# Experts' products in plain float32 instead of high and low parts, and two jobs' result stores moved ahead of row stores

## What was changed

Weights, rows and Silu outputs stay in float32, and each product is one float32 matmul. The splits on ScalarE, VectorE and GpSimd go; VectorE copies the turned rows. The pairs of weights in DRAM go: the up weights are loaded from the input, and the down weights from a copy that eight DMAs lay out during the first eight batches. `send_result(0)` and `send_result(1)` move ahead of the last eight row stores on GpSimd.

```diff
-            def load_piece(n): ...
-            def store_piece(n): ...
             for b in range(B):
                 for n in range(PAIRS):
-                    if n == 4:
-                        if b > 0:
-                            store_piece(b - 1)
-                        load_piece(b)
+                    if n == 4 and b < EXP:
+                        sp.dma_start(down_d[b].rearrange("p (k e) -> p k e", k=HK),
+                                     w2[b].rearrange("(k p) e -> p k e", p=128)).then_inc(laid_out, 16)
...
-                sp.dma_start(wUp[:, j % DEEP, :, :].bitcast(FP),
-                             pairs_d[bass.ds(e, 1), 0].rearrange("a p s h -> p (a s) h")).then_inc(up_in[j % DEEP], 16)
+                sp.dma_start(wUp[:, j % DEEP, :], w1[bass.ds(e, 1), :, :].rearrange("a p h -> p (a h)"))\
+                    .then_inc(up_in[j % DEEP], 16)
...
-                split_piece(b)
...
             send(B - 4)
             send(B - 3)
+            send_result(0)
             fill_rows(B - 1)
+            send_result(1)
             send(B - 2)
             send(B - 1)
-            for j in range(JOBS):
+            for j in range(2, JOBS):
                 send_result(j)
...
-            def split_x(j):
-                act.wait_ge(x_turned, j + 1)
-                past(act, up, HK * (j - 1))
-                act.activation(xH[:, j % 2, :], psX[:, 0:ET], ACT.Copy).then_inc(x_high, 1)
...
-            def split_f(j, k):
-                act.wait_ge(silu, HK * j + k + 1)
-                if k == 0:
-                    past(act, down, j - 1)
-                act.activation(FH[:, j % 2, k, :], F[:, j % 2, k, :], ACT.Copy).then_inc(high, 1)
...
-                pe.matmul(out, wUp[:, j % DEEP, 0, at], xH[:, par, :], start=True, stop=False)
-                pe.matmul(out, wUp[:, j % DEEP, 0, at], xL[:, par, :], start=False, stop=False)
-                pe.matmul(out, wUp[:, j % DEEP, 1, at], xH[:, par, :], start=False, stop=True).then_inc(up, 1)
+                pe.matmul(psH[:, k % 2, 0:ET], wUp[:, j % DEEP, 128 * k:128 * k + 128], xT[:, j % 2, :],
+                          start=True, stop=True).then_inc(up, 1)
...
-                pe.wait_ge(low, HK * j + k + 1)
-                par, at = j % 2, slice(128 * k, 128 * k + 128)
-                out = psE[:, 0:ET]
-                pe.matmul(out, wDown[:, j % DEEP, 0, at], FH[:, par, k, :], start=(k == 0), stop=False)
-                pe.matmul(out, wDown[:, j % DEEP, 0, at], FL[:, par, k, :], start=False, stop=False)
-                mm = pe.matmul(out, wDown[:, j % DEEP, 1, at], FH[:, par, k, :], start=False, stop=(k == HK - 1))
+                pe.wait_ge(silu, HK * j + k + 1)
+                mm = pe.matmul(psE[:, 0:ET], wDown[:, j % DEEP, 128 * k:128 * k + 128], F[:, j % 2, k, :],
+                               start=(k == 0), stop=(k == HK - 1))
...
-            def split_x(j):
-                dve.wait_ge(x_high, j + 1)
+            def take_x(j):
+                dve.wait_ge(x_turned, j + 1)
                 past(dve, up, HK * (j - 1))
+                dve.tensor_copy(xT[:, j % 2, :], psX[:, 0:ET]).then_inc(x_ready, 1)
                 dve.tensor_copy(row_u[:, j, :], x[:, j % DEEP, :, E:ROW].rearrange("p k a -> p (k a)"))\
                     .then_inc(rows_known, 1)
-                dve.tensor_tensor(xL[:, j % 2, :], psX[:, 0:ET], xH[:, j % 2, :].bitcast(FP), ALU.subtract)\
-                    .then_inc(x_low, 1)
-
-            def split_f(j, k):
-                dve.wait_ge(high, HK * j + k + 1)
-                if k == 0:
-                    past(dve, down, j - 1)
-                dve.tensor_tensor(FL[:, j % 2, k, :], F[:, j % 2, k, :], FH[:, j % 2, k, :].bitcast(FP), ALU.subtract)\
-                    .then_inc(low, 1)
```

More of the change, by code:

```diff
@@ L162, in program @@
                  (b2T[:], b2.rearrange("x p -> p x"))]
-        pairs_d = nc.dram_tensor("pairs_d", (EXP, 2, 128, 2, HID), FP, kind="Internal").ap()
+        down_d = nc.dram_tensor("down_d", (EXP, 128, HID), FP, kind="Internal").ap()
         block = ctx.enter_context(nc.Block(no_gpsimd_drain=True))
@@ L170, in program @@
         attention(nc, block, sm, planned, x_v, X, ident, modT, mv, rstd, Wq, bq, Wk, bk, Wv, bv, Wo, bo, rel, c, wmod,
-                  ahead, rw1_s, rb1T, rw2_s, rb2T, w1, w2, pairs_d, rows, slot_u, earlier, ones,
+                  ahead, rw1_s, rb1T, rw2_s, rb2T, w1, w2, down_d, rows, slot_u, earlier, ones,
                   slots_d, sent, p2, firstrow, expert, fill, filled, b1T, b2T, out_v)
@@ L243, in attention @@
         yT = t("yT", [128, S])
-        raw = t("raw", [128, HID])
-        pair = t("pair", [128, 2, HID], FR)
-        one = t("one", [128, HID])
         stats2 = t("stats2", [128, 2, 6])
@@ L309, in attention @@
         with ExitStack() as weight_tiles:
-            wUp = weight_tiles.enter_context(nc.sbuf_tensor("wUp", [128, DEEP, 2, HID], FR))
-            wDown = weight_tiles.enter_context(nc.sbuf_tensor("wDown", [128, DEEP, 2, HID], FR))
+            wUp = weight_tiles.enter_context(nc.sbuf_tensor("wUp", [128, DEEP, HID], FP))
+            wDown = weight_tiles.enter_context(nc.sbuf_tensor("wDown", [128, DEEP, HID], FP))
         y1 = t("y1", [128, TT, E])
@@ L314, in attention @@
         x = t("x", [128, DEEP, EK, ROW])
-        xH = t("xH", [128, 2, ET], FR)
-        xL = t("xL", [128, 2, ET], FR)
+        xT = t("xT", [128, 2, ET])
         F = t("F", [128, 2, HK, ET])
         yE = t("yE", [128, 2, ET])
-        FH = t("FH", [128, 2, HK, ET], FR)
-        FL = t("FL", [128, 2, HK, ET], FR)
         y = t("y", [128, HELD, EK, E])
@@ L358, in attention @@
             sm("ctx_done"))
-        raw_in, one_done, pair_high, pair_done, pair_out = (
-            sm("raw_in"), sm("one_done"), sm("pair_high"), sm("pair_done"), sm("pair_out"))
+        laid_out = sm("laid_out")
         m_full, m_dve, m_act, x_full, x_dve, x_act = (
@@ L377, in attention @@
         down_in = [sm(f"down_in{k}") for k in range(DEEP)]
[L378 to L381, removed]
+        x_turned, x_ready, rows_known = sm("x_turned"), sm("x_ready"), sm("rows_known")
+        up, silu, down, y_biased, y_turned, y_rows = (
+            sm("up"), sm("silu"), sm("down"), sm("y_biased"), sm("y_turned"), sm("y_rows"))
         def of_tile(engine, j):
@@ L463, in _ @@
             read(B - 1, PAIRS - 1)
-            store_piece(B - 1)
             sp.wait_ge(ahead_in, 16 * len(ahead))
-            sp.wait_ge(pair_out, 16 * B)
+            sp.wait_ge(laid_out, 16 * EXP)
             def load_x(j):
@@ L483, in load_down @@
                 past(sp, down, j + 1 - DEEP)
-                sp.dma_start(wDown[:, j % DEEP, :, :].bitcast(FP),
-                             pairs_d[bass.ds(e, 1), 1].rearrange("a p s h -> p (a s) h")).then_inc(down_in[j % DEEP], 16)
+                sp.dma_start(wDown[:, j % DEEP, :], down_d[bass.ds(e, 1), :, :].rearrange("a p h -> p (a h)"))\
+                    .then_inc(down_in[j % DEEP], 16)
             sp.wait_ge(planned, 1)
@@ L561, in normalise @@
                 pool.tensor_tensor(nrm[:], nrm[:], rep(rstd[:, at], 2, E), ALU.mult).then_inc(nrm_done, 1)
[L563 to L569, removed]
             for i in range(4):
@@ L575, in _ @@
                 pool.memset(tile[:], 0.0).then_inc(pads_zero, 1)
-            then(pool.memset(one[:], 1.0))
             pool.memset(power[:], -0.5)
@@ L818, in unit @@
                 act.wait_ge(up, HK * j + k + 1)
-                past(act, low, HK * (j - 2) + k + 1)
+                if k == 0:
+                    past(act, down, j - 1)
                 act.activation(F[:, j % 2, k, :], psH[:, k % 2, 0:ET], ACT.Silu,
@@ L832, in weighted_part @@
                 if c == 0:
-                    act.wait_ge(x_low, JOBS)
+                    act.wait_ge(x_ready, JOBS)
                 past(act, summed, c - 1)
@@ L848, in part @@
                     unit(j, k, which[j])
[L849 to L854, removed]
                 elif k == HK + 1 and j >= 2:
@@ L869, in _ @@
             sums(B - 1)
-            split_x(0)
             act.wait_ge(m_full, M_FULL["y", B - 1])
@@ L1105, in turn_x @@
                 pe.wait_ge(x_in[j % DEEP], arrivals(j))
-                past(pe, x_high, j)
-                past(pe, x_low, j)
+                past(pe, x_ready, j)
                 past(pe, pt_done, 2 * STEPS if j == 0 else 0)
@@ L1124, in go_up @@
                     pe.wait_ge(up_in[j % DEEP], arrivals(j))
-                    pe.wait_ge(x_low, j + 1)
+                    pe.wait_ge(x_ready, j + 1)
                 past(pe, silu, HK * j + k - 1)
                 past(pe, max_done, 4 * STEPS if (j, k) == (0, 0) else 0)
-                par, at = j % 2, slice(128 * k, 128 * k + 128)
-                out = psH[:, k % 2, 0:ET]
-                pe.matmul(out, wUp[:, j % DEEP, 0, at], xH[:, par, :], start=True, stop=False)
-                pe.matmul(out, wUp[:, j % DEEP, 0, at], xL[:, par, :], start=False, stop=False)
```

(7 more changed lines are left out.)

## What the kernel has to compute

```python
h = layernorm(x) * (1 + ca) + sa                 # x: (16, 256, 128)
x = x + ga * attention(h)                        # 16 heads of 8, relative positions
h = layernorm(x) * (1 + cb) + sb

logits = silu(h @ rw1 + rb1) @ rw2 + rb2         # router, 8 experts
k_logits, k_index = top_k(logits, 2)
k_prob = softmax(k_logits)
out = 0
for e in range(8):
    we = sum(where(k_index == e, k_prob, 0))     # per token
    out += we * (silu(h @ w1[e] + b1[e]) @ w2[e] + b2[e])   # 128 -> 512 -> 128
x = x + gb * out
```

## Baseline

| | us |
|---|---|
| median of 3 runs | 757.22 (754.64 to 760.11) |
| the profiled execution's own time | 753.1 |
| its span | 751.3 |
| TensorE takes up the jobs again after its longest gap | 593.64 |
| busy in the stretch 660 to 680 us: TensorE, ScalarE, VectorE, GpSimd | 20.00, 17.71, 12.83, 12.12 |
| the same at 582 to 586 us | 0.00, 0.00, 0.00, 3.08 |
| GpSimd's splitting of weights, 32 instructions of 1.27 to 1.52 us each, from 49.8 us to about 514 us | about 41 in all |

### One profiled run, no edit

One profiled execution on the slowest core, in us unless ns is written; L12 is line 12 of the kernel. 1 busy time (PEld: TensorE's weight loads), 2 busy tenths in 40 slices (PEclk: granted clock), 3 DMA queues, 4 the chain that ended last, 5 costly groups with the idle time before them and its releaser, 6 DMA issues. The chain is left out here.

```text
span 751.3 us, 17826 instructions
## 1 busy us (share of the span) xinstructions
PE 606.6 (81%) x4964; PEld 452.5 (60%) x4964; DVE 567.8 (76%) x1974; ACT 577.0 (77%) x1712; POOL 476.1 (63%) x585
## 2 busy tenths in 40 slices
PE   6577799899888897798988889876786399999940
PEld 4355466566565564565656556544576399999940
DVE  6799798899799798887969878775576266666627
ACT  4178799889898797887979769796753389888824
POOL 2673585585787876868658696653455456555655
PEclk9789899999999999999989999898998699999975
DMA  5999789778797796877869768681955599889318
GB/s 155 314 240 276 218 255 280 242 236 265 223 277 241 210 279 214 249 222 218 259 190 277 227 207 259 187 259 46 302 162 175 158 290 283 277 272 283 107 57 279
DMA packets 183286, 172.25 MB, mean 229 GB/s; under 512 B 18115, under 2 KB 167396, under 8 KB 183190
## 3 DMA queue, kind: packets, MB, share of 16 engines
q1 hardware_dynamic: 177926, 162.54, 71.5%
q0 software_dynamic: 4832, 8.44, 3.2%
q10 hardware_dynamic: 432, 0.14, 0.1%
HBM read 97.94 MB, written 74.63 MB: 230 GB/s over the span
## 5 line engine op out<-in xcount | busy, mean ns | idle before, releaser
L750 ACT ACTIVATE P<-NS,nmax 128x256 f32<-128x256 f32 x512 | 254.3, 504 | 45.6 <-DVE nmax L1393 40.8
L1393 DVE CUSTOM_DVE_ANT_0 NS<-psS,bias 128x256 f32<-128x256 f32 x512 | 185.1, 416 | 4.5 <-issue 2.0
L1348 DVE COPY stage<-psDist 128x768 f32<-128x768 f32 x125 | 118.1, 945 | 59.7 <-issue 22.9
L1033 PE MATMUL psT<-ident,P 128*128 128x128 f32 x1024 | 141.3, 282 | 11.9 <-ACT PT L761 11.1
L761 ACT ACTIVATE PT<-psT 128x512 f32<-128x512 f32 x256 | 136.9, 586 | 12.3 <-remote 12.3
L1033 PEld LDWEIGHTS psT<-ident,P 128*128 128x128 f32 x1024 | 120.3, 146 | 34.7 <-ACT P L750 17.3
L652 POOL DMA_INDIRECT results_d<-y,row_u x87 | 86.8, 998 | 61.3 <-ACT y L814 39.6
L750 ACT ACTIVATION_READ_ACCUMULATOR P<-NS,nmax 128x1 f32 x512 | 100.1, 195 | 0.0
L820 ACT ACTIVATE F<-psS,b1T 128x384 f32<-128x384 f32 x116 | 65.8, 582 | 43.8 <-PE psS L1132 23.0
L1015 PE MATMUL psS<-Kst,Qst 32*128 32x256 f32 x512 | 67.0, 341 | 39.3 <-DVE nmax L1393 34.7
L1537 DVE TENSOR_TENSOR FL<-F,FH 128x384 fp32r<-128x384 f32 x116 | 61.5, 553 | 35.9 <-issue 24.4
(11 more groups left out here) (268 smaller groups left out, 1300.1 us busy)
## 6 DMA issues: line engine op xcount, KB each, us to landing
dist_d<-stage SPq DMA_DIRECT2D x128, 384.0 KB, 3.4
bias<-dist_d SPq DMA_DIRECT2D x256, 192.0 KB, 3.3
wUp<-pairs_d SPq DMA_DIRECT2D x29, 512.0 KB
wDown<-pairs_d SPq DMA_DIRECT2D x29, 512.0 KB
pairs_d<-pair SPq DMA_DIRECT2D x16, 512.0 KB, 4.3
x<-slots_d SPq DMA_DIRECT2D x29, 193.5 KB
raw<-in_L_ffn_w_dram SPq DMA_DIRECT2D x16, 256.0 KB, 4.5
y<-results_d SPq DMA_DIRECT2D x16, 256.0 KB, 5.2
```

What stands on the lines that cost most here:

```text
L750: act.activation(P[:, p % 2, h, q, :], NS[:, p % 2, h, q, :], ACT.Exp, scale=-1.0, bias=nmax[:, p % 2, k:k + 1], accum_out=lsum[:, b % 2, ...
L1033: mm = pe.transpose(psT[:, h, S * k + 128 * q:S * k + 128 * q + 128], P[:, p % 2, h, q, 128 * k:128 * k + 128], ident[:])
L1348: dve.tensor_copy(stage[:, p % STAGES, :, :, :], bank[:, :, 0:2 * RW].rearrange("p h (q c) -> p h q c", q=2)).then_inc(dist_out, 1)
L1393: dve.tensor_tensor_reduce(NS[:, p % 2, h, q, :], psS[:, h, S * q:S * q + S], bias[:, p, h, q, :], 1.0, 3e38, ALU.add, ALU.min, nmax[:, p ...
```

## Measured

Slower: a run takes 1.4% more time than it did.

The changed kernel takes 767.25 us (median of 10 runs, 760.66 to 776.51); the kernel before took 755.98 us (10 runs, 749.20 to 760.11) beside it. The ratio is 1.0143, 95% interval 1.0094 to 1.0193: slower by 1.4%, some 11 us. Two of the ten runs of the changed kernel, 776.51 and 776.14 us, were slow ones, and the ratio leaves them out. The profiled executions' spans are 751.3 and 764.8 us.

A forecast was written before the change was run, and what follows sets the result against it. TensorE was taken to bound the kernel where the change acts; plus 24, plus 1, minus 6, minus 2 and minus 2 made plus 15 us together. Forecast 771 us, 8 times in 10 between 759 and 782.

The forecast's parts named there:

- The product's price: TensorE, experts' jobs: a float32 product of 384 columns costs an estimated 0.645 us, eight per job 5.16 us against about 4.15.
- Some 24 jobs at 1.0 us more, plus 24 us: TensorE's full stretch, 593.6 to about 714 us: job period rises by 1.0 to about 6.0 us, plus 24 us.
- The gap: ScalarE's 16.0 us idle before 593.0 us, taken as caused by GpSimd's run of stores, which ends some 6 us earlier.
- Plus 1 for the first jobs: Five jobs before the full stretch, sharing TensorE with the router: dearer products and shorter chains about cancel, plus 1 us.
- minus 6 for the gap: ScalarE's idle time before 593.0 us: two jobs' six stores move largely into GpSimd's idle time, minus 6 us.
- GpSimd's splittings and half the weight traffic gone, minus 2 with the attention part: Attention part: GpSimd's 16 splittings and half the weight traffic are off the path, minus 2 us.
- The last job's chain loses its splits, minus 2: End of the kernel: the last job's chain no longer contains splits, minus 2 us.
- The rival: The gap vanishes altogether, first jobs' chains and attention shorten more: about 24 - 16 - 10 leaves 755 us; no separate chance given.

## Afterwards

### Why the prediction was right: a dearer product on the engine that sets the pace

The forecast was 771 us, between 759 and 782, slower by over 1%; the kernel came to 767.25 us, 1.4% slower. **The main cause is the price of a product on TensorE.** One float32 matmul of 384 columns takes 0.645 us, the three float32r matmuls that it replaces take 3 x 0.173 = 0.52 us, and TensorE is the busy engine in the experts' jobs, 20.00 us of every 20. A job went from 5.03 to 5.88 us. With only the products replaced, and every split, pair and order left in place, the period was 5.89 us and the kernel 2.2% slower (ratio 1.0220, 1.0135 to 1.0305). The period is the surer of the two numbers, since the attention part of that kernel's profiled execution was 7.5 us longer without a known cause.

The Trainium skill, "FP8 and Floating Point Precision", section TensorE Precision Notes, says that true FP32 goes through the array in four passes, high and low parts each by each. The trace agrees about: 0.645 us for a float32 product against 0.173 us for a float32r one is 3.7 to one. If each float32r product is one such pass, which the page does not say, the kernel before made three passes for a product, and the changed one makes four.

Point by point:

- *The product's price, read from other float32 products.* The router's products of 256 columns, in the kernel before already, took 0.43 us each; scaled to 384 columns that gave 0.645 us, and 0.645 us was measured. This step carried the forecast.
- *Some 24 jobs at 1.0 us more, plus 24 us: too large by 3 us.* From the restart after the long gap to the last turn of a result it was 126.84 us before and 147.97 us after, plus 21.1. The eight products did cost 1.00 us more a job than the 24 before, but the period rose by only 0.85 us, since the rest of the job (two turns and what lies between) fell from 0.87 to 0.72 us. Before, the turn of the rows took 0.41 us to the first float32r product behind it and the turn back 0.25 us, and these two products took 0.28 and 0.26 us to the next, where others took 0.17. Now each turn takes 0.33 us, and only the product behind the turn of the rows takes 0.07 us more than the others. The forecast had taken the rest of the job as unchanged.
- *The gap is caused by GpSimd's unbroken run of indirect stores, and ends 6 us earlier with two jobs' stores moved: right.* The run's last store started at 589.70 us before and 583.70 us after; ScalarE began again at 593.01 and 586.33 us. With only the stores moved, in the kernel before, the kernel was faster, ratio 0.9940 (0.9900 to 0.9979). With the float32 products and the old order it was slower than the whole change, ratio 1.0197 (1.0108 to 1.0285) against 1.0143 (1.0094 to 1.0193); these intervals overlap, but its run ended at 592.08 us and ScalarE began again at 593.55. With the run cut in two by a wait, ScalarE halted twice, and began again 1.4 and 2.5 us after the ends of the two runs.
- *Plus 1 for the first jobs, minus 6 for the gap: minus 5 forecast, minus 6.6 measured* between the first job's turn and the restart (60.29 to 53.72 us). What ends this stretch is the end of GpSimd's run. The moved stores took 4.2 us off it with high and low parts and 7.4 us with float32; but of the 7.4 us some 3.3 were there before the first moved store began, in one execution of each kernel, so of the 6.6 us some 4 can be put down to the stores, and where the rest comes from stays open.
- *GpSimd's splittings and half the weight traffic gone, minus 2 with the attention part: not seen, 0.1 us.* GpSimd's busy time in the first 520 us fell from 351.4 to 310.8 us, and the first job's rows were turned at 533.35 and 533.24 us. Forty-one microseconds of work went, and nothing shows that any of them lay on the path. In four profiled executions with the attention part of the kernel before, this turn came at 533.35, 533.80, 536.29 and 540.81 us, so one execution of each kernel cannot rule out 2 us either.
- *The last job's chain loses its splits, minus 2: half the size, and for another reason.* From the last turn of a result to the end it was 30.82 us before and 29.87 us after. But no split lies in that stretch, and with only the products replaced and every split in place it was 29.68 us. What went is a wait for GpSimd: before, the last job's first store started 2.99 us behind that turn, right behind the stores of the job before; after, with jobs that follow each other more slowly, GpSimd was free and the store started 1.85 us behind the turn. Where the splits do lie, ahead of the last turn, TensorE's waits in the last three jobs fell from 3.5 to 2.9 us.

The terms add up: -0.1 - 6.6 + 21.1 - 0.9 = 13.5 us, the difference of the two profiled spans; the medians lie 11.3 us apart. The forecast's terms add up to plus 15, which makes 772 us from the 757.22 us known then, and the forecast said 771. That plus 15 lies so near 13.5 is in part luck: two terms were forecast 4.5 us too high together, and two others 3.0 us too low.

The rival, that the gap and the chains would shorten so far that the dearer products are paid for, failed on the gap: TensorE's idle time there fell from 15.4 to 10.6 us and did not vanish, since eight row stores and three result stores still run in one piece behind three of the moved ones: the run takes 17.6 us in place of 22.1.

### What to carry to other kernels

Price a change of a product's type on the engine that is full in that stage, from a product of the same type in the same trace, scaled by its columns; fewer instructions, half the traffic and two relieved engines are worth nothing beside a full TensorE. A change made of two parts can hide a gain in a loss: here the order of the stores alone was worth 0.6%, and the products lost 2.0%. Spread long lists of indirect stores into idle time of GpSimd; a wait that only puts them off makes the next run longer. And where another engine ends a gap, ask when the gap ends, not how long it is: an engine that reaches the gap sooner only waits longer in it.

### What the runs showed of the hardware beyond the forecast

GpSimd's unbroken runs of eight to seventeen indirect stores, one each 1.26 to 1.29 us as a rule, held up other engines that had no semaphore to wait for on GpSimd at that point: ScalarE worked on for six to nine microseconds into a run, then stood until 1.4 to 2.5 us after the end of its last store. Five profiles agree; the end of the last store and ScalarE's restart were 590.68 and 593.01 us (before), 584.68 and 586.33 us (changed), 592.08 and 593.55 us (float32 products, old order), 589.36 and 591.77 us (high and low parts, stores moved), and 579.59 and 580.96, 605.64 and 608.16 us (high and low parts, run cut in two by a wait). In the sixth, with only the products replaced, ScalarE crept on in pieces until 599.86 us, 1.6 us after the end of its run. SyncE was slowed as well: issuing four padding transfers took 11.3 us during the run of before (577.3 to 588.6 us) and 5.3 us when the run was cut. Not every run did it to the full: during the eight row stores from 548.8 to 559.3 us in the kernel before, ScalarE stood for 3.3 us and began again at 557.5, ahead of their end; with the float32 products, in either order, the same eight stores held it for 5.7 and 5.9 us, until 1.4 and 1.7 us after their end. Runs of three stores in the steady jobs held TensorE's pace up nowhere. What the halted engines waited for, no view shows; it was not tested.
